# Issuing the transposing DMAs of normed keys and queries from SyncE, between its loads, instead of from ScalarE

**Trace summary.** One profiled execution on the slowest core, in us unless ns is written; L12 is line 12 of the kernel. 1 busy time (PEld: TensorE's weight loads), 2 busy tenths in 40 slices (PEclk: granted clock), 3 DMA queues, 4 the chain that ended last, 5 costly groups with the idle time before them and its releaser, 6 DMA issues.

```text
span 597.5 us, 7369 instructions; the slowest of 8 cores (594.0 to 597.5 us)
## 1 busy us (share of the span) xinstructions
PE 581.1 (97%) x2632; PEld 424.9 (71%) x2632; DVE 410.5 (69%) x533; ACT 333.5 (56%) x453; POOL 254.3 (43%) x219
## 2 busy tenths in 40 slices
PE   3999999999999999999999999999999999999997
PEld 3888888888765566556888887888775566555776
DVE  1677666566767788977456456666666778887775
ACT  2445564445427777788354354555417777787552
POOL 0266652222207757565254553222206756567000
PEclk8899999999999999999999999999999999999999
DMA  6998749997730013233449669977730014243651
GB/s 168 336 262 202 199 89 232 233 241 199 209 105 2 0 50 127 97 115 115 143 126 206 170 156 230 251 209 212 208 88 1 2 35 137 75 141 106 194 173 39
DMA packets 56004, 87.91 MB, mean 147 GB/s; under 512 B 36256, under 2 KB 36512, under 8 KB 55968
## 3 DMA queue, kind: packets, MB, share of 16 engines
q1 hardware_dynamic: 20160, 73.41, 40.3%
q10 hardware_dynamic: 35808, 14.03, 13.8%
HBM read 76.41 MB, written 2.62 MB: 132 GB/s over the span
## 4 chain that ended last, share of the span: by engine, by line
PE 81%; DVE 6%; ACT 4%; issue 3%; POOL 3%; DMA 2%; ACTq 0%; SPq 0%; DVEq 0%
PE ps_s L548 11%; PE ps_s L550 11%; PE ps_s L549 11%; PE ps_c L597 3%; PE ps_pv L615 3%; PE ps_wo L548 3%; PE ps_wo L550 3%; PE ps_wo L549 3%; PE ps_s L733 3%; PE ps_pv L613 3%; PE ps_pv L612 3%; PE ps_s L739 3%; PE ps_s L734 3%; PE ps_s L735 3%; PE ps_c L548 2%
## 5 line engine op out<-in xcount | busy, mean ns | idle before, releaser
L530 POOL TENSOR_TENSOR p_lo<-e,p_hi 128x512 fp32r<-128x512 f32 x96 | 129.3, 1351 | 64.6 <-ACT p_hi L845 64.4
L548 PE MATMUL ps_s<-w_hi,kv_hi 128*128 128x512 f32 x320 | 131.2, 410 | 7.3 <-DVE w_lo L411 7.1
L550 PE MATMUL ps_s<-w_hi,kv_lo 128*128 128x512 f32 x320 | 125.8, 393 | 0.0
L549 PE MATMUL ps_s<-w_lo,kv_hi 128*128 128x512 f32 x320 | 125.6, 393 | 0.0
L411 DVE TENSOR_TENSOR s_lo<-stage,s_hi 128x1024 fp32r<-128x1024 f32 x68 | 88.5, 1307 | 47.1 <-ACT s_hi L406 43.9
L406 ACT ACTIVATE s_hi<-stage 128x1024 fp32r<-128x1024 f32 x68 | 71.3, 1055 | 78.2 <-PE ps_pv L550 33.6
L835 ACT ACTIVATE e<-ps_s,exp_scale 128x512 f32<-128x512 f32 x96 | 65.8, 685 | 44.0 <-PE ps_s L739 43.0
L411 DVE TENSOR_TENSOR kv_lo<-stage,kv_hi 128x1024 fp32r<-128x1024 f32 x52 | 65.4, 1258 | 17.6 <-ACT kv_hi L406 16.3
L548 PEld LDWEIGHTS ps_s<-w_hi,kv_hi 128*128 128x128 f32 x320 | 61.1, 191 | 20.0 <-DVE w_lo L411 8.3
L510 POOL TENSOR_TENSOR n<-kn,n 128x512 f16<-128x512 f32 x32 | 44.2, 1380 | 72.8 <-ACT n L906 72.8
L1036 DVE TENSOR_REDUCE mx<-ps_c 128x1 f32<-128x512 f32 x96 | 63.8, 681 | 9.3 <-PE ps_c L597 9.1
(11 more groups left out here) (182 smaller groups left out, 998.4 us busy)
## 6 DMA issues: line engine op xcount, KB each, us to landing
stage<-in_w_stream SPq DMA_DIRECT2D x76, 512.0 KB, 4.2
stage<-in_ctx_t SPq DMA_DIRECT2D x32, 512.0 KB, 6.5
stage<-in_w_kv SPq DMA_DIRECT2D x20, 512.0 KB, 4.0
stage<-x_s SPq DMA_DIRECT2D x12, 512.0 KB, 4.5
xr<-in_x ACTq DMA_DIRECT2D x4, 512.0 KB, 13.2
x_s<-xr ACTq DMA_DIRECT2D x4, 512.0 KB, 3.7
xo<-in_x ACTq DMA_DIRECT2D x1, 512.0 KB, 4.0
out<-y ACTq DMA_DIRECT2D x2, 256.0 KB, 2.1
```

The costliest lines, as they stand in the source:

```text
L530: nc.gpsimd.tensor_tensor(p_lo[:, i % 3, :], e32[:, i % E_SLOTS, :], p_hi[:, i % 3, :].bitcast(F32), ALU.subtract).then_inc(s_plo, 1)
L548: nc.tensor.matmul(o, w[0], x[0], start=first, stop=False)
L549: nc.tensor.matmul(o, w[0], x[1], start=False, stop=False)
L550: return nc.tensor.matmul(o, w[1], x[0], start=False, stop=last)
```

**Starting point.**

- median of 3 runs: 600.62 us (600.52 to 603.48)
- profiled execution, its time: 599.26 us
- its span, slowest core: 597.5 us (cores: 594.0 to 597.5 us)
- TensorE busy: 581.1 us, 97%; it holds 81% of the chain that ended last
- VectorE, ScalarE, GpSimd busy: 410.5 (69%), 333.5 (56%), 254.3 us (43%)
- queue q1 (SyncE's loads): 73.41 MB, 40.3% of 16 engines' span
- queue q10 (ScalarE's DMAs, the transposes among them): 14.03 MB, 13.8%
- idle of ScalarE before e<-ps_s, released by TensorE: 43.0 us
- SyncE's waits for VectorE's split parts: 194.2, 190.5 and 141.0 us

**Computes.**

```python
ln = layernorm(x)
kv = concat([ctx, ln], axis=1)                 # 1536 rows
q = rms_norm(ln @ Wq) * q_norm_w               # 32 heads of 128
k = rms_norm(kv @ Wk) * k_norm_w               # 8 heads of 128
v = kv @ Wv
x = x + softmax(q @ k.T / sqrt(128)) @ v @ Wo
f = layernorm(x)
gates = softmax(top16(f @ Wr.T))               # 64 experts
h = einsum("nd,krd->nkr", f, A)
x = x + einsum("nkr,kdr->nd", h * gates, B) * 2.0
```

**Change tried.** ScalarE no longer waits for a normed tile and issues no transposing DMA. SyncE does both: its loads and the 32 transposes are put into one order, a load by the step in which the piece six loads earlier is split (plus 0.3), a transpose by the step of its norm plus 1.8. So the transpose of step s comes behind the loads of step s+1 and ahead of those of step s+2.

```diff
+def sync_order():
+
+    order = [(-2, "load", LOADS[k]) if k < STAGES else (JOBS[LOADS[k - STAGES]][0] + 0.3, "load", LOADS[k])
+             for k in range(len(LOADS))]
+    order += [(NORMS[m][0] + 1.8, "turn", m) for m in range(len(NORMS))]
+    order.sort(key=lambda entry: entry[0])
+    return [(kind, n) for _, kind, n in order]
+
+SYNC_ORDER = sync_order()
...
             def _(sp):
...
-                for i in LOADS:
-                    load(i)
+                def store_turned(m):
+                    _, kind, _, r = NORMS[m]
+                    sp.wait_ge(s_n16l, m + 1)
+                    to = k_t[:, :, :, r * P:(r + 1) * P] if kind == "k" else q_t[:, r, :, :, :]
+                    sp.dma_start_transpose(to.rearrange("p l h t -> p (l h) t"),
+                                           n16[:, m % N_SLOTS, :, :].rearrange("p l d -> p (l d)"))\
+                        .then_inc(s_kq[m % N_SLOTS], 16)
+
+                for kind, n in SYNC_ORDER:
+                    if kind == "turn":
+                        store_turned(n)
+                    else:
+                        load(n)
...
             def _(act):
...
-                def store_turned(m):
-                    _, kind, _, r = NORMS[m]
-                    act.wait_ge(s_n16l, m + 1)
-                    to = k_t[:, :, :, r * P:(r + 1) * P] if kind == "k" else q_t[:, r, :, :, :]
-                    act.dma_start_transpose(to.rearrange("p l h t -> p (l h) t"),
-                                            n16[:, m % N_SLOTS, :, :].rearrange("p l d -> p (l d)"))\
-                        .then_inc(s_kq[m % N_SLOTS], 16)
...
                         for i in first_jobs[:1]:
                             split_hi(act, i)
-                        for m in norms_at(s - 2):
-                            store_turned(m)
                         for i in first_jobs[1:]:
                             split_hi(act, i)
```

**Outcome.** The edit hardly moved the run time (-0.28%).

The kernel with the change took 599.14 us in the median of 17 runs, against 600.55 us for the kernel before in 17 runs beside it: a ratio of 0.9972, with a 95% interval of 0.9961 to 0.9983. That is 1.4 us of the medians, small but clear of its interval.

A forecast was written before the change was run, and what follows sets the result against it. TensorE was taken to bound the kernel, busy 581.1 us of 597.5; taking about 39 us of issues off ScalarE would gain only 0 to 0.5 us, so 600.5 us was expected, between 598.5 and 603.5.

The forecast's parts named there:

- SyncE has the time, and the transposes fit between its loads: SyncE's queue: it waited 525 us for slots; each 1.23 us transpose fits a 2.2 us gap between loads.
- a load was expected up to 3.7 us later behind a transpose: Queue shared by loads and transposes: a load can land some 3.7 us later, mostly slack, as loads run two steps ahead.
- The list of those waits: TensorE's waits on other engines: about 12 us, of which 8.9 us at the start, for constants and the first weights.
- no other wait is over 0.7 us in total: TensorE beyond the two waits of the start: no other wait totals over 0.7 us, and none names a DMA.
- the gain is 0 to 0.5 us: Whole kernel: at most 0.7 us lost to p_lo and 0.3 us to copies is freed, in attention steps without transposes.
- ScalarE has room: ScalarE with the transposes still on it: its largest waits are on TensorE, and it is busy 56% of the span.
- The other side of the forecast: Stretches with three loads per step: late loads cost TensorE 0.5 us in a dozen steps, 607 us; chance of slower 0.16.
- the ring: Slots that SyncE's loads wait for, 525 us in all; it runs about two steps ahead.

**Why the prediction was right, and where it was wrong.**

The forecast was 600.5 us, between 598.5 and 603.5 us, with no difference within 0.5% as the likeliest. The time was 599.14 us (ratio 0.9972, interval 0.9961 to 0.9983), inside the range and within 0.5%, but faster and not equal. That it fell inside says little for the mechanism: 0.5% is 3 us here, and the cause of the gain wasn't in the forecast.

The main cause of the gain: two stalls of TensorE, one in the first V step of each half, are gone on every core. Before, two of TensorE's products started 0.50 and 0.33 us behind the one ahead of them; with the change 0.23 and 0.22 us. The two stretches of 100 products around them fell from 23.07 us or more to 22.67 us each, 0.8 us together. With the transposes on SyncE and only an idle activation in the old place of the transpose on ScalarE, both stalls returned on all eight cores. On a second chip, where the change was measured again, the mean span of all cores fell by 0.82 us (595.12 us against 595.94 us). At equal granted clock it is 1.2 us by an estimate (the mean clock was 0.9926 with the change and 0.9933 without, and 0.001 of it goes with 0.5 us of a core's span), of which the stalls make 0.8 us; the rest is most likely the second gain below.

- SyncE has the time, and the transposes fit between its loads: right. The transpose ended at 116.62 us, right ahead of the load at 116.67 us, context loads landed 5.4 us after their issue in the median (6.5 before) where a load was expected up to 3.7 us later behind a transpose, and nothing in TensorE's row waits for a load.
- TensorE bounds the kernel, and 39 us of issues off ScalarE give at most what TensorE waits for: the frame was right, 97% busy in both kernels. The list of those waits was not. The step that failed is "no other wait is over 0.7 us in total" with "the gain is 0 to 0.5 us". It was read from the waits of the products alone. In its place the runs showed two waits for the last quarter of the V weights that cost 0.4 us each, and delays of single cores in the first K steps. A product that starts late since its weights do shows up in the row of the weight loads, which had 8.3 us in 3 waits for w_lo where the products' row had 7.1 us in one.
- "ScalarE has room": true in the mean (56% busy) and false in the one step that counts. In the last K step of a half, the four splits of the V weights come behind the transpose. It held ScalarE for 0.69 us and put VectorE's splits 0.6 us back.
- The 0.6 us alone cost nothing. With all transposes left on ScalarE and only GpSimd's subtraction made to start half a microsecond later, TensorE didn't stall on the four cores at full clock, though ScalarE was held for 0.70 us as ever. Before the change, that subtraction got in ahead of the last split, which took 2.19 us in place of 1.21. The Trainium skill, SBUF — State Buffer, in the section on SBUF's two separate sides, calls the port pair that VectorE and GpSimd share an exclusive lock that one of them holds for a whole instruction; the traces agree, as in each pair one operation is stretched, by 1.0 us on VectorE or by 0.5 to 0.7 us on GpSimd, and which of them it is depends on which started first. The ends show it more sharply: in the traces of the two kernels, whichever came second ended 1.08 us (VectorE's split) or 1.03 us (GpSimd's subtraction) after the end of the first, to 0.01 us, however far they overlapped. On the second chip, at full clock on all cores, the same later subtraction removed the stall of the second half on all eight and that of the first half on five; on the other three GpSimd still came first, and they stalled.
- The reverse shows the same: with the change in place and an idle activation of 0.94 us on ScalarE where the transpose had stood, no DMA moved, the split took 2.19 us again, the stall of 0.4 us was back on every core in both halves, which makes 0.9 us; the mean span of the cores rose by 0.5 us and the undisturbed median by 0.3 us (599.03 us against 598.78 us). At equal granted clock the mean span rose by 0.8 us, by the estimate, so direction and place are shown in the trace and the size is borne out by an estimate, not by the time itself.
- A second gain was also left out. An issue of a transpose took 1.23 us as a rule but up to 4.4 us in the first K steps, where the DMA engines are busy all the time. On ScalarE this delays the copy of xr and the splits. In three traces of kernels with the transposes there and TensorE at full clock, 5 of 24 cores lost 0.6 to 2.4 us in the first K steps and ahead of the first switch, beside the two stalls, which is 0.3 us in the mean of the 24; in one, TensorE waited 1.02 us behind an issue of 3.64 us. In three traces with the transposes on SyncE none of 24 cores did, though issues took up to 4.24 us there too. This is about what the mean span at equal clock fell by beyond the stalls (0.4 us). No run changed it alone, so that it is the rest of the gain is argued and not shown. In the Trainium skill, Perfetto Trace Analysis, the section on a DMA instruction by HWDGE has the reported span of an issue run until the sequencer is free for its next instruction; that agrees with ScalarE starting nothing before 38.48 us in that case.
- What stays open: 1.4 us was measured first and 0.9 us the second time, with an interval of 0.9 us either way between two equal kernels. As times these can't tell 0.8 us from 1.4 us. Removing the stalls alone, with the transposes still on ScalarE, gave 599.9 us against 599.81 us (interval 0.9974 to 1.0008), 1.0 us above the change. In its trace three cores of the first half still stalled and three were late for the other reason; it neither shows nor refutes the full 0.8 us as a time, and it speaks for a part of the gain beside the stalls.
- Part of the spread has nothing to do with the transposes. Four of 24 cores with the transposes on ScalarE and four of 24 with them on SyncE were granted half the clock (1.2 GHz) for 3.4 us at about 570 us, behind three short waits of TensorE, and lost 1.5 us by it, nearly twice the two stalls.
- The other side of the forecast, loads that leave the ring late, did not come with the change. It came when two of the transposes were only issued one step later on ScalarE: both stalls went, three transposes stood closer together at the start of the V steps, the issue behind the moved one took up to 5.1 us, loads came late, and the kernel took 602.29 us against 600.38 us. Part of that time may be the delays in the first K steps, where the slowest core of its trace lost 4.3 us. On six of the eight cores the late loads cost 1.1 to 5.3 us. So the danger was real, and the place of a transpose matters to it.

**What to carry to other kernels.**

Average room on an engine says nothing about the step in which it stands ahead of the work that a bound engine needs next: look at the switches, where new weights are split just in time, and read the waits of the weight loads beside those of the products. A DMA issue is best kept off an engine that computes on the path, since its length grew here where the DMA engines were full (1.23 to 4.4 us), while an engine that only issues can wait. When a delay of some tenths costs a microsecond, look for two engines whose order at a shared resource it has turned round.

**What was not expected of the hardware.**

One VectorE split of 128x1024 took 2.19 us in place of 1.21 when GpSimd's subtraction had started 0.1 to 0.3 us before it (0.6 us on two cores), and GpSimd's took 1.87 to 2.03 us in place of 1.35 when the split was first. The second of the two always ended 1.08 us or 1.03 us behind the first, whatever the overlap. With two transposes issued 3.3 us apart in place of 7.5, the issue of the second took up to 5.1 us and that of the next up to 3.7 us, and TensorE waited for late operands in V steps up to tens of microseconds later, with the same number of DMAs and bytes. On cores that were granted a clock of 0.81 at the switches, with products 0.26 us apart, the same split of 2.19 us cost 0 to 0.23 us in place of 0.4. A stretch at half the clock of 3.4 us at about 570 us fell on 8 of 48 cores and cost each 1.5 us, more than the change gains in the mean span.
